# A deformable convolution on one core: calibrations moved forward at the head of the offsets' stage, and the first strip's offsets prepared one batch earlier

## The chip, the cores and the metric

The kernel runs on one core of one Trainium2 chip. The metric is device time in microseconds (us), lower is better. Before the change the median of three runs is 3069.17 us (3065.54 to 3071.71).

## The reference

The input is x of 4 images of 64x64 pixels with 256 channels, and a coarse map of 32x32 pixels with 256 channels. Cut to what matters:

```python
fine = group_norm(x)                       # 32 groups
coarse_up = resize(coarse, 64x64, 'bilinear')
attn = sigmoid(mean(fine) @ attend_w)
fine_cal = (fine * (attn + 1)) @ select_w
align = concat([fine_cal, coarse_up * 2]) @ offset_w
om = conv3x3(align, om_w) + om_b           # 216 channels: 8 groups x 9 taps x (y, x, mask)
val = bilinear samples of coarse_up at base + offsets, times sigmoid(mask)
out = x + relu(einsum('kc,kcf->f', val, dcn_w) + dcn_b) + fine_cal
```

## The kernel before

The program has three stages that follow one another; each engine runs a list of instructions written out by hand, and semaphores order the engines against one another.

**First stage** (`statistics_and_weights`): the statistics of x, and the offset weights merged with the 3x3 weights. It leaves tiles that the second stage still reads: among them `att` (the attention weights), `gmean`, `st`, `rim_raw` and `first_row`.

**Second stage** (`offsets_and_calibration`): 32 batches of 512 pixels (8 rows of an image), numbered g = 0 to 31, with 8 to an image. For one batch PE (TensorE) does these steps:

- `turn_x(g)` (L696): 8 transposes of the loaded x tile `xchunk` into the two `cal` banks. ACT (ScalarE) copies them to `xs` (`keep_x`, L825); DVE (VectorE) scales them to `xn` (`normalise`, L950).
- `calibrate(g)` (L716): 8 products of 512 columns into `cal`. ACT copies them to `slab` (`keep_slab`, L832), DVE adds x (`add_x`, L982) and sets the halo rows (`halo`). The next `turn_x` needs the `cal` banks free, so it waits for `add_x`.
- DVE combines rows of `slab` into four tiles j = 0 to 3 (`mix_rows`: L1011 makes `mix`, L1007 the remainder), and ACT makes the leading part of each in between (`keep_fine`, L841). `mix_rows(g)` needs the halo of batch g + 1.
- `convolve(g, o)` (L772) for o = 0 and 1: 72 products of 256 columns each, 18 for each j. The coarse image's share are `coarse_groups(u, o, dy)` (L747): for each dy in 0 to 2, 12 products and 6 products into three `zb` banks, which ACT empties (`keep_groups`, L870 and L872).
- DVE upsamples those sums (`upsample_rows` L1046, `smooth_columns` L1067) and adds the products (`add_products`, L1083 to L1092) into `omT` (its tile is named `shared` in the rows), which SP stores to `om_d` (L643).

In a batch PE goes `calibrate(g + 2)`, `convolve(g, 0)`, one set of coarse groups (54 products), `turn_x(g + 3)`, `convolve(g, 1)`. Ahead of the first batch stands an opening in which batches 0 to 2 are turned and 0 and 1 calibrated between the coarse groups of the first unit. The last two batches have no coarse groups, no turn and no calibration left.

The order of the opening on PE, and `convolve`'s wait:

```python
coarse_groups(0, 0, 0, range(1, 3))
calibrate(0, 0)
coarse_groups(0, 0, 1, range(0, 1))
turn_x(1, 1)
coarse_groups(0, 0, 1, range(1, 3))
calibrate(1, 1)
turn_coarse(1)
turn_x(2, 2)
...
w(pe, "fine_lo", 4 * (g + 1))        # in convolve: all four tiles of the batch
```

**Third stage** (`sample_and_project`): the image in strips of rows; samples are taken with products of weight tiles (L1240, L1246, L1268) and projected (L1663). The first strip's offsets are prepared in the second stage, by the helpers of `strip_steps`: SP loads them (`load_offsets`, 18 DMAs, L119), PE turns them (4 transposes, L124), ACT copies them and takes the sigmoid (L129, L138), and DVE works out the positions (10 operations, L153 to L161, and one product, L1129). This is done in the batch for which `prepares(g)` is true. Its tiles lie in the two `xchunk` tiles, through which x itself is loaded, so the load waits until the last `turn_x`. When the second stage ends, DVE works out a flag (far, row, worst, L1136 to L1143), for which all engines wait at the head of the third.

Of the kernel before, what the change touches and what calls it, by code (L numbers as in the profile page):

```python
# [83 lines left out]
def strip_steps(nc, sem, chunk, tables, ident, om_d):  # L84

    om_s = chunk[0][0:TAPC * 5, 0:512].rearrange("c (t h x) -> c t h x", t=2, h=2)
    om = chunk[0][:, 512:512 + 2 * NOM].rearrange("p (x c) -> p x c", x=2)
    quad = lambda i: chunk[1][:, 4 * GK * i:4 * GK * (i + 1)].rearrange("p (t x k) -> p t x k", t=2, x=2)
    pair = lambda i: chunk[1][:, 2 * GK * i:2 * GK * (i + 1)].rearrange("p (x k) -> p x k", x=2)
    pos, lo = quad(0), quad(1)  # L90
    mask, coef = pair(4), [pair(5), pair(6)]
    hi = chunk[0][:, 512:512 + 4 * GK].rearrange("p (t x k) -> p t x k", t=2, x=2)
# [73 lines left out]
def statistics_and_weights(nc, block, sem, lasting, x, coarse, attend_w, select_w, om_w, om_b, offset_w, ident_d, gmean_d, coords_d, ident, tables,  # L166
# [9 lines left out]
    with ExitStack() as ctx:  # L176
        sb = lambda name, shape, dt=f32: ctx.enter_context(nc.sbuf_tensor(name, shape, dt))
        gmean = lasting("gmean", [128, 128])
        att = lasting("att", [128, CH, C])
# [3 lines left out]
                      lasting("first_row", [HC, C]), lasting("rim_raw", [128, 2, C]), lasting("omb", [OMC, 2]),  # L183
# [3 lines left out]
        st = lasting("st", [128, CH, B, SB, 6])  # L187
# [36 lines left out]
        @block.sync  # L224
        def _(sp):
            sp.dma_start(ident[:], ident_d).then_inc(w_loaded, 16)
            sp.dma_start(ow[:], offset_w.rearrange("(i p) m -> p i m", p=128)).then_inc(w_loaded, 16)
            for n in range(NBUF):
                sp.dma_start(chunk[n][:], x_v[n]).then_inc(x_loaded[n], 16)
            sp.dma_start(omw[:], om_w.rearrange("u v (m p) o -> p (u v) m o", p=128)).then_inc(omw_loaded, 16)  # L230
            sp.dma_start(gmean[:], gmean_d).then_inc(consts, 16)
            sp.dma_start(att[:], attend_w.rearrange("(h p) f -> p h f", p=128)).then_inc(consts, 16)
# [110 lines left out]
        def _(act):  # L343
            pixels = coarse.rearrange("b h w c -> (b h w) c")
            act.dma_start(early.first_row[:], pixels[0:HC]).then_inc(early.loaded, 16)
# [112 lines left out]
        def group_means(pe):  # L458
            pe.wait_ge(consts, 32)
            pe.wait_ge(chain, 1)  # L460
            nc.tensor.matmul(small[:, 0:8], gmean[:], mv[:, :, :, 0].rearrange("p h b -> p (h b)"),
                             start=True, stop=True).then_inc(gm_done, 1)

        def group_variances(pe):
            pe.wait_ge(chain, 5)
            nc.tensor.matmul(small[:, 8:16], gmean[:], flat(var), start=True, stop=True).then_inc(gv_done, 1)
# [51 lines left out]
def offsets_and_calibration(nc, block, sem, ended, counted, early, gate, x, coarse, cpad, wf, wc, scale, shift, om_d, r_d, flag, shared, chunks, strip, tables):  # L518
# [12 lines left out]
    with ExitStack() as ctx:  # L531
        sb = lambda name, shape, dt=f32: ctx.enter_context(nc.sbuf_tensor(name, shape, dt))
        ident, sel, cs, omb32, cT, rim_c = early.ident, early.sel, early.cs, early.omb32, early.cT, early.rim_c
        chunk = [t[:].rearrange("p (t c) -> p t c", t=4) for t in chunks]
# [35 lines left out]
        def prepares(g):  # L570

            return isinstance(g, int) and g == NS - 3
# [47 lines left out]
        def _(sp):  # L620
# [47 lines left out]
            def batch(b):  # L668
                for n in range(SB):
# [18 lines left out]
        def _(pe):  # L688
# [70 lines left out]
            def convolve(g, i, o):  # L759
                w(pe, "fine_lo", 4 * (g + 1))  # L760
# [6 lines left out]
                for j in range(4):  # L767
                    k = 0
# [17 lines left out]
            coarse_groups(0, 0, 0, range(1, 3))  # L786
            calibrate(0, 0)
            coarse_groups(0, 0, 1, range(0, 1))
            turn_x(1, 1)
            coarse_groups(0, 0, 1, range(1, 3))  # L790
            calibrate(1, 1)
            turn_coarse(1)
            turn_x(2, 2)

            def batch(b):
                for n in range(SB):
# [4 lines left out]
                    calibrate(g + 2, n + 2)  # L801
                    convolve(g, n, 0)
# [15 lines left out]
        def _(act):  # L818
# [124 lines left out]
        def _(dve):  # L943
# [962 lines left out]
def conv_preact(nc, x, coarse, attend_w, select_w, offset_w, om_w, om_b, dcn_w, dcn_b, ident, gmean, coords, out):  # L1906
# [3 lines left out]
    with nc.sbuf_tensor("flag", [1, 1], i32) as flag, ExitStack() as sems, ExitStack() as kept, nc.Block() as block:  # L1910
        first, second, third = (lambda name, stage=stage: sems.enter_context(nc.semaphore(f"{stage}_{name}")) for stage in "abc")
        keep = lambda name, shape: kept.enter_context(nc.sbuf_tensor(name, shape, f32))
        id128, shared, chunks = keep("ident", [128, 128]), keep("shared", [128, 2 * BLK * 128]), [keep(f"xchunk{i}", [128, 4 * C]) for i in range(2)]
# [3 lines left out]
        strip = strip_steps(nc, third, chunks, tables, id128, om_d)  # L1917
        with ExitStack() as ctx:
            wf, wc = ([ctx.enter_context(nc.sbuf_tensor(f"{name}{q}", [128, CH, rows, 3, NOM], f32r)) for q in range(2)]
                      for name, rows in (("wf", 4), ("wc", 3)))  # L1920
# [3 lines left out]
                                                        offset_w, ident, gmean, coords, id128, tables, wf, wc, scale, shift)  # L1924
            ended, stored = offsets_and_calibration(nc, block, second, ended, counted, early, gate, x, coarse, cpad, wf, wc, scale, shift, om_d, r_d, flag, shared,
                                                    chunks, strip, tables)
# [43 lines left out]
```

## Time and profile before

| | us |
|---|---|
| median of three runs | 3069.17 |
| lowest, highest | 3065.54, 3071.71 |
| the profiled execution, its own time | 3072.08 |
| its span in the trace | 3070.3 |
| PE busy | 2980.7 |
| DVE busy | 2492.7 |
| ACT busy | 1490.4 |
| mean granted clock of PE | 0.985 |

The first stage ends at about 134 us of the span, the second at about 1107 us, and the third fills the rest. A granted clock of 1.00 is 2.4 GHz, of 0.50 it is 1.2 GHz.

### The profile page before, as it was taken

How to read it: one execution, taken by the hardware profiler on the slowest of the kernel's cores; microseconds unless marked ns; L12 is line 12 of the kernel's file. 1: busy time of each engine (PE TensorE's matmuls, PEld its weight loads, DVE VectorE, ACT ScalarE, POOL GpSimd, SP SyncE). 2: the span in 40 equal slices, each digit the busy share in tenths (PEclk: the TensorE clock that was granted, in tenths of full speed). 3: DMA queues.
4: the chain of work that ended last, by engine and by line, in shares of the span. 5: the costliest groups of instructions: out<-in, count | busy, mean ns of one | idle time of the engine just before them, and what ended most of it. 6: DMA issues, size and time to landing. Idle time of an engine off the chain costs nothing.

```text
span 3070.3 us, 85063 instructions
## 1 busy us (share of the span) xinstructions
PE 2980.7 (97%) x33798; PEld 2617.2 (85%) x33798; DVE 2492.7 (81%) x4298; ACT 1490.4 (49%) x2776; POOL 249.6 (8%) x453
## 2 busy tenths in 40 slices
PE   6999999999999959999999999999999999999999
PEld 6889999989999947888888888888888888888887
DVE  4678888878888898888888888888888888888881
ACT  0132222222222136666666666666666666666662
POOL 2000000000000011010001101001010101101010
PEclk8999999999999979999999999999999999999999
DMA  6333333323233242222322233432222322232221
GB/s 208 125 136 47 63 74 59 63 45 67 51 57 56 35 66 49 66 59 66 82 56 67 58 65 59 83 64 57 66 58 65 79 64 63 57 66 59 65 64 52
DMA packets 451839, 210.17 MB, mean 68 GB/s; under 512 B 230980, under 2 KB 446420, under 8 KB 451284
## 3 DMA queue, kind: packets, MB, share of 16 engines
q1 hardware_dynamic: 422976, 159.66, 27.1%
q10 hardware_dynamic: 23484, 27.78, 2.8%
q0 software_dynamic: 4992, 17.31, 1.6%
q8 instruction: 274, 4.49, 0.6%
q14 instruction: 113, 0.93, 0.1%
HBM read 104.73 MB, written 55.23 MB: 52 GB/s over the span
## 4 chain that ended last, share of the span: by engine, by line
PE 94%; DVE 3%; DMA 1%; issue 1%; ACT 0%; SPq 0%; POOL 0%; ACTq 0%; POOLq 0%; DVEq 0%
PE eb L1663 34%; PE conv L772 18%; PE tb L1246 16%; PE vb L1268 10%; PE zb L747 7%; PE cal L716 4%; PE wps L256 2%; PE eb L1281 1%; PE cal L696 1%; PE tb L124 1%; DMA omw<-in_L_conv_om_w 1%; DVE wt L1240 1%; PE xps L316 1%; DVE st L416 0%; PE zb L772 0%
## 5 line engine op out<-in xcount | busy, mean ns | idle before, releaser
L1663 PE MATMUL eb<-val,wd 128*128 128x256 f32 (+1 forms) x4680 | 1218.4, 384 | 2.9 <-POOL gate L1459 2.9
L1251 ACT COPY wtT<-tb 128x512 f32<-128x512 f32 x1152 | 666.4, 585 | 623.4 <-PE tb L1246 621.8
L1663 PEld LDWEIGHTS eb<-val,wd 128*128 128x128 f32 x4680 | 793.8, 190 | 123.5 <-issue 59.8
L1246 PE MATMUL tb<-ident,wt 128*128 128x128 f32 x4608 | 696.0, 274 | 23.2 <-DVE wt L1240 20.4
L1240 DVE TENSOR_TENSOR wt<-taps_all 128x768 f32<-128x768 f32 x768 | 698.7, 951 | 24.0 <-PE tb L1246 21.6
L1246 PEld LDWEIGHTS tb<-ident,wt 128*128 128x128 f32 x4608 | 571.2, 141 | 132.4 <-DVE wt L1240 23.5
L772 PE MATMUL conv<-fine,wf 128*108 128x256 f32 x4464 | 570.4, 288 | 9.0 <-DVE fine L1007 6.5
L772 PEld LDWEIGHTS conv<-fine,wf 128*108 128x108 f32 x4464 | 550.0, 173 | 24.9 <-issue 17.4
L1621 DVE COPY val<-vb 128x432 f32<-128x432 f32 (+1 forms) x384 | 212.8, 554 | 257.6 <-PE vb L1268 257.4
L747 PE MATMUL zb<-cT,wc 128*108 128x272 f32 (+1 forms) x1728 | 234.5, 295 | 0.0
L747 PEld LDWEIGHTS zb<-cT,wc 128*108 128x108 f32 x1728 | 229.5, 174 | 0.5 <-issue 0.5
L872 ACT COPY z<-zb 108x238 f32<-108x238 f32 (+2 forms) x192 | 55.2, 325 | 349.8 <-PE zb L747 349.8
L1523 ACT COPY val<-vb 128x432 f32<-128x432 f32 (+1 forms) x384 | 201.0, 523 | 19.7 <-PE vb L1268 8.3
L1437 POOL COPY val<-val 128x12 f32<-128x12 f32 x256 | 101.2, 427 | 1322.0 <-ACT val L1523 886.6
L1046 DVE SCALAR_TENSOR_TENSOR part<-z,part 108x544 f32<-108x544 f32 (+2 forms) x304 | 177.5, 632 | 4.4
L1223 DVE SCALAR_TENSOR_TENSOR taps_all<-taps_all 128x1152 f32<-128x1152 f32 x128 | 173.0, 1352 | 3.9 <-ACT taps_all L1219 3.9
L1214 ACT ACTIVATE taps_all<-taps_all 128x1152 f32<-128x1152 f32 x128 | 150.4, 1175 | 37.9 <-DVE taps_all L1209 37.9
L1219 ACT ACTIVATE taps_all<-taps_all,k 128x1152 f32<-128x1152 f32 x128 | 161.7, 1263 | 0.1
L1268 PE MATMUL vb<-wtT,win 64*32 64x144 f32 x8192 | 157.8, 286 | 3.3 <-DVE val L1621 2.3
L1268 PE MATMUL vb<-wtT,shared 64*32 64x144 f32 x8192 | 158.2, 286 | 2.2 <-issue 2.2
L1007 DVE TENSOR_TENSOR fine<-mix,fine 128x528 fp32r<-128x528 f32 x128 | 90.2, 705 | 86.4 <-ACT fine L841 83.6
L1268 PEld LDWEIGHTS vb<-wtT,win 64*32 64x32 f32 x8192 | 119.7, 105 | 25.6 <-issue 25.0
(161 smaller groups left out, 2568.9 us busy)
## 6 DMA issues: line engine op xcount, KB each, us to landing
val<-val SPq DMA_DIRECT2D x128, 396.0 KB, 3.8
xchunk<-om_d SPq DMA_DIRECT2D x1152, 12.0 KB
chunk<-in_x SPq DMA_DIRECT2D x32, 512.0 KB, 5.6
xchunk<-in_x SPq DMA_DIRECT2D x32, 512.0 KB, 4.1
r_d<-r POOLq DMA_DIRECT2D x32, 512.0 KB, 3.2
rt<-r_d SPq DMA_DIRECT2D x63, 256.0 KB, 4.4
out<-ot ACTq DMA_DIRECT2D x63, 256.0 KB, 2.1
om_d<-shared SPq DMA_DIRECT2D x64, 216.0 KB
```

The source lines that it names most:

```text
L747: last = nc.tensor.matmul(bank[0:OMC, 0:m * cols].rearrange("p (y x) -> p y x", y=m), wc[wp][:, h, dy, dx, OMC * o:OMC * (o + 1)], cT[i % ...
L772: last = nc.tensor.matmul(product(g, o, j), wf[wp][:, h, j, dx, OMC * o:OMC * (o + 1)], fine[i % 2][ip][:, j, h, :, dx:dx + W], start=(k = ...
L1046: last = nc.vector.scalar_tensor_tensor(out=pr(t, at, m), in0=zr(dy, place, m), scalar=factor, in1=add_to, op0=ALU.mult, op1=ALU.add)
L1219: nc.scalar.activation(tap[q], tap[q], ACT.Identity, bias=k34[:], scale=-0.5).then_inc(chain, 1)
L1223: nc.vector.scalar_tensor_tensor(out=tap[q], in0=tap[q], scalar=0.5, in1=tap[q], op0=ALU.mult, op1=ALU.max).then_inc(chain, 1)
L1240: return nc.vector.tensor_tensor(wt[b][:, PER * d:PER * (d + 1), WQ * u:WQ * (u + 1)].rearrange("p k (a b) -> p k a b", a=WIN), of_rows(0) ...
L1246: last = nc.tensor.transpose(tb[b][:, 128 * j:128 * j + 128], wt[half][:, 4 * i + j, :], ident[:])
L1251: return nc.scalar.copy(dst, src) if e == "act" else nc.vector.tensor_copy(dst, src)
L1268: last = nc.tensor.matmul(bank_of(u, v)[32 * c:32 * c + 32, :, :, at:at + 4], win[part, window(j), 32 * c:32 * c + 32], weights[:, c, :, : ...
L1523: nc.scalar.copy(val[:, 0, :, 6 * p + 2:6 * p + 6, x:x + values.shape[3]], values).then_inc(sems["kept_near"], 1)
L1621: nc.vector.tensor_copy(val[:, 1, :, 6 * p + 2:6 * p + 6, x:x + values.shape[3]], values).then_inc(sems["kept_far"], 1)
L1663: done = nc.tensor.matmul(eb[q][:, 256 * fo:256 * fo + rows], wd[:, half, k, 128 * fo:128 * fo + 128], val[:, half, k, at:at + rows // W, ...
```

## The change

Five things are changed.

- The strip's tiles move out of `xchunk` into two tiles `held`, which stay for the whole program; in the first stage `att`, `rim_raw`, `st`, `gmean` and `first_row` lie in them. `xchunk` becomes a tile of the second stage.
- SP loads the first strip's offsets in its round for g = 30, ahead of the store of batch 26, instead of behind the whole loop.
- `prepares(g)` is true for g = 28 instead of g = 29, so the transposes on PE, the copy and the sigmoid on ACT and the eleven operations on DVE each come one batch earlier.
- `convolve` waits for each tile j in turn (only for o = 0) instead of for all four at its start.
- The opening is reordered on PE, ACT and DVE, and in batch 0 `convolve(0, 0)` goes ahead of `calibrate(2)`.

```diff
-def strip_steps(nc, sem, chunk, tables, ident, om_d):
+def strip_steps(nc, sem, held, ident, om_d):
...
-        gmean = lasting("gmean", [128, 128])
-        att = lasting("att", [128, CH, C])
+        att = held[0][:, 0:512].rearrange("p (h f) -> p h f", h=CH)
+        rim_raw = held[0][:, 512:1024].rearrange("p (e f) -> p e f", e=2)
+        st = held[1][:, 0:6 * CH * NS].rearrange("p (h b n k) -> p h b n k", h=CH, b=B, k=6)
+        gmean = held[1][:, 384:512]
+        first_row = held[1][0:HC, 512:768]
...
-        chunk = [t[:].rearrange("p (t c) -> p t c", t=4) for t in chunks]
+        chunk = [sb(f"xchunk{i}", [128, 4, C]) for i in range(2)]
...
-            return isinstance(g, int) and g == NS - 3
+            return isinstance(g, int) and g == NS - 4
...
+                    if isinstance(g, int) and g == NS - 2:
+                        strip.load_offsets(sp, 0, True, strip.sems["om_loaded"])
                     store_offsets(b + (n - BEHIND) // SB, (n - BEHIND) % SB)
             loop(sp, batch)
-            w(sp, "x_turned", 2 * NS)
-            strip.load_offsets(sp, 0, True, strip.sems["om_loaded"])
...
             def convolve(g, i, o):
-                w(pe, "fine_lo", 4 * (g + 1))
...
                 for j in range(4):
+                    if o == 0:
+                        w(pe, "fine_lo", 4 * g + j + 1)
...
             gate.attention(pe)
-            coarse_groups(0, 0, 0, range(1, 3))
+            coarse_groups(0, 0, 0, range(1, 2))
             calibrate(0, 0)
+            coarse_groups(0, 0, 0, range(2, 3))
+            turn_x(1, 1)
             coarse_groups(0, 0, 1, range(0, 1))
-            turn_x(1, 1)
-            coarse_groups(0, 0, 1, range(1, 3))
             calibrate(1, 1)
             turn_coarse(1)
+            coarse_groups(0, 0, 1, range(1, 3))
             turn_x(2, 2)
...
-                    calibrate(g + 2, n + 2)
-                    convolve(g, n, 0)
+                    if isinstance(g, int) and g == 0:
+                        convolve(g, n, 0)
+                        calibrate(g + 2, n + 2)
+                    else:
+                        calibrate(g + 2, n + 2)
+                        convolve(g, n, 0)
...
             gate.gating(act)
-            keep_groups(0, 0, 0, range(1, 3))
+            keep_groups(0, 0, 0, range(1, 2))
             act.wait_ge(s["cleared"], CLEARED)
             keep_slab(0, 0)
+            keep_groups(0, 0, 0, range(2, 3))
+            keep_x(1, 1)
             keep_groups(0, 0, 1, range(0, 1))
-            keep_x(1, 1)
-            keep_groups(0, 0, 1, range(1, 3))
             keep_slab(1, 1)
+            keep_groups(0, 0, 1, range(1, 2))
+            keep_fine(0, 0)
+            keep_groups(0, 0, 1, range(2, 3))
             split_coarse(1, 1)
             keep_x(2, 2)
             pad_rows(act, coarse, cpad, s["rows_padded"])
-            keep_fine(0, 0)
...
             halo(1, 1)
+            mix_rows(0, 0)
             rest_of_coarse(1, 1)
             normalise(2, 2, 0)
-            mix_rows(0, 0)
```

On PE, from the opening's second calibration to the first convolution (`turned` is the bank of the coarse rows, and `conv` with `fine` is the convolution), before:

```order
L716 MATMUL cal<-xn,sel 128x512 [waits b_xn_done]
L716 MATMUL cal<-xn,sel 128x512 x3
L707 MATMUL turned<-ident,cs 128x128 [waits a_c_lo,b_c_ready]
L707 MATMUL turned<-ident,cs 128x128 x3
L696 MATMUL cal<-ident,xchunk 128x128 [waits b_r_done,b_x_ready0]
L696 MATMUL cal<-ident,xchunk 128x128 x3
L696 MATMUL cal<-ident,xchunk 128x128 [waits b_r_done]
L696 MATMUL cal<-ident,xchunk 128x128 x3
L716 MATMUL cal<-xn,sel 128x512 [waits b_xn_done]
L716 MATMUL cal<-xn,sel 128x512 x3
L772 MATMUL conv<-fine_0,wf 108x256 [waits b_fine_lo]
```

and now, from the turn of batch 2:

```order
L698 MATMUL cal<-ident,xchunk 128x128 [waits b_r_done,b_x_ready0]
L698 MATMUL cal<-ident,xchunk 128x128 x3
L698 MATMUL cal<-ident,xchunk 128x128 [waits b_r_done]
L698 MATMUL cal<-ident,xchunk 128x128 x3
L775 MATMUL conv<-fine_0,wf 108x256 [waits b_fine_lo]
L775 MATMUL conv<-fine_0,wf 108x256 x5
L775 MATMUL conv<-fine_1,wf 108x256 x6
L775 MATMUL conv<-fine_0,wf 108x256 x6
L775 MATMUL conv<-fine_0,wf 108x256 [waits b_fine_lo]
```

The calibration of batch 2 no longer stands between the turn and the convolution, 36 coarse products stand between the second calibration and the turn instead, and each 18 products of the convolution have a wait of their own.

On ACT, in the opening (`z` are coarse groups kept, `cT` the split coarse rows, `cpad` the DMAs of the padded coarse image), before:

```order
L832 COPY slab<-cal 128x8x64 x2
L872 COPY z<-zb 108x306 x2
L825 COPY xs<-cal 128x512 x2
L870 ACTIVATE z<-zb,omb 108x306 x2
L872 COPY z<-zb 108x306 x2
L832 COPY slab<-cal 128x8x64 x2
L854 CAST cT_0<-turned 128x16x32
L855 CAST cT_0<-turned 128x16x2
L825 COPY xs<-cal 128x512 x2
L57 DMA cpad<-in_L_conv_coarse 32x8192 x4
L59 DMA cpad<-in_L_conv_coarse 4x3x8192
L59 DMA cpad<-in_L_conv_coarse 4x7x8192
```

and now, from the second calibration's copy:

```order
L840 COPY slab<-cal 128x8x64 x2
L878 ACTIVATE z<-zb,omb 108x306 x2
L849 CAST fine_0<-mix 128x528 x4
L880 COPY z<-zb 108x306 x2
L862 CAST cT_0<-turned 128x16x32
L863 CAST cT_0<-turned 128x16x2
L833 COPY xs<-cal 128x512 x2
L57 DMA cpad<-in_L_conv_coarse 32x8192 x4
```

The four casts of batch 0 (`fine_0<-mix`) stood behind the six DMAs of `cpad`; now they stand ahead of them, of the split of the coarse rows and of the copy of batch 2.

On DVE, the eleven operations of the first strip (named `xchunk` before, `held` now) stood behind the last sums of batch 29:

```order
L1087 TENSOR_TENSOR part<-part,conv 108x4x64
L1092 TENSOR_TENSOR shared<-part,conv 108x4x64 x2
L153 TENSOR_TENSOR xchunk<-xchunk,base_y 128x2x36
L154 TENSOR_TENSOR xchunk<-xchunk,base_x 128x2x36
...
L1129 TENSOR_TENSOR xchunk<-xchunk 128x144
L973 TENSOR_TENSOR z<-z,rim 108x6x7x2
L973 TENSOR_TENSOR z<-z,rim 108x6x2
```

and now they stand behind those of batch 28:

```order
L1097 TENSOR_TENSOR part<-part,conv 108x4x64
L1102 TENSOR_TENSOR shared<-part,conv 108x4x64 x2
L153 TENSOR_TENSOR held<-held,base_y 128x2x36
L154 TENSOR_TENSOR held<-held,base_x 128x2x36
...
L1139 TENSOR_TENSOR held<-held 128x144
L1056 SCALAR_TENSOR_TENSOR part<-z 108x544 x2
```

The same operations now precede the upsampling of batch 29, not that of batch 30.

## Rows read from the trace of the kernel before

**Rows 1.** The page: the chain by engine, and the weight loads of the convolution

```profile
PE 94%; DVE 3%; DMA 1%; issue 1%; ACT 0%; SPq 0%; POOL 0%; ACTq 0%; POOLq 0%; DVEq 0%
...
L772 PEld LDWEIGHTS conv<-fine,wf 128*108 128x108 f32 x4464 | 550.0, 173 | 24.9 <-issue 17.4
```

**Rows 2.** Windows: busy us of PE, PEld, DVE, ACT, POOL; then granted clock

```profile
171.00:174.00 3.00, 2.22 (x3) 1.18 (x4) 1.97 (x4) 0.00 (x0) 0.00 (x0) 0.55 0.99 264
...
500.00:600.00 100.00, 100.00 (x748) 93.95 (x747) 85.52 (x152) 24.66 (x59) 2.46 (x4) 1.00 0.29 51
...
1081.00:1084.00 3.00, 2.56 (x12) 2.57 (x13) 2.93 (x7) 0.00 (x0) 0.00 (x0) 0.50 0.00 0
```

**Rows 3.** The chain that ended last, two pieces of the steady stretch: start, us, what

```profile
828.11 8.77 PE conv L772 x72
836.88 7.08 PE zb L747 x54
```

**Rows 4.** Timeline of the opening: start, us, engine, line, operation, [idle before <-releaser]

```profile
146.80 5.53 PE L747 MATMUL zb<-cT,wc 128*108 128x306 f32 x36
...
148.44 1.00 DVE L950 TENSOR_SCALAR xn<-xs,scale,shift 128x512 f32<-128x512 f32 x2
...
164.41 3.60 PE L716 MATMUL cal<-xn,sel 128*128 128x512 f32 x8
...
168.28 0.60 PE L696 MATMUL cal<-ident,xchunk 128*128 128x128 f32 x4
...
168.53 0.61 ACT L854 CAST cT<-turned 128x512 fp32r<-128x512 f32 x1
...
171.78 5.15 PE L716 MATMUL cal<-xn,sel 128*128 128x512 f32 x8 [1.71 <-DVE xn L950]
...
174.34 1.16 ACT L841 CAST fine<-mix 128x528 fp32r<-128x528 f32 x2 [3.64 <-issue]
...
179.13 0.36 DVE L973 TENSOR_TENSOR z<-z,rim 108x108 f32<-108x108 f32 x1
...
179.27 9.00 PE L772 MATMUL conv<-fine,wf 128*108 128x256 f32 x72 [2.34 <-DVE fine L1007]
...
193.86 0.75 DVE L1092 TENSOR_TENSOR shared<-part,conv 108x256 f32<-108x256 f32 x2
...
196.00 9.02 PE L772 MATMUL conv<-fine,wf 128*108 128x256 f32 x72
```

**Rows 5.** Timeline of batches 26 to 31

```profile
961.95 15.00 SPq L643 DMA_DIRECT2D om_d<-shared  x16
...
1019.85 8.97 SPq L119 DMA_DIRECT2D xchunk<-om_d  x18
...
1028.63 0.42 DVE L1083 TENSOR_TENSOR part<-part,conv 108x256 f32<-108x256 f32 x1 [1.31 <-PE conv L772]
...
1044.93 0.75 DVE L1092 TENSOR_TENSOR shared<-part,conv 108x256 f32<-108x256 f32 x2
...
1047.71 0.54 PE L124 MATMUL turned<-ident,xchunk 120*128 120x120 f32 x4
...
1048.04 9.01 PE L772 MATMUL conv<-fine,wf 128*108 128x256 f32 x72
...
1057.09 0.42 DVE L1083 TENSOR_TENSOR part<-part,conv 108x256 f32<-108x256 f32 x1 [1.92 <-PE conv L772]
...
1059.33 0.23 DVE L153 TENSOR_TENSOR xchunk<-xchunk,base_y 128x72 f32<-128x72 f32 x1
...
1059.56 8.99 PE L772 MATMUL conv<-fine,wf 128*108 128x256 f32 x72 [2.51 <-DVE shared L1092]
...
1062.09 0.40 DVE L973 TENSOR_TENSOR z<-z,rim 108x84 f32<-108x84 f32 x2
...
1081.44 11.01 PE L772 MATMUL conv<-fine,wf 128*108 128x256 f32 x72 [4.12 <-DVE fine L1007]
...
1101.25 0.42 DVE L1083 TENSOR_TENSOR part<-part,zb 108x256 f32<-108x256 f32 x1 [1.47 <-PE zb L772]
```

More of the change, by code:

```diff
@@ L81 @@
 CONSTS = 16
-def strip_steps(nc, sem, chunk, tables, ident, om_d):
[L86 to L89, printed above, removed]
+def strip_steps(nc, sem, held, ident, om_d):
+    om_s = held[0][0:TAPC * 5, 0:512].rearrange("c (t h x) -> c t h x", t=2, h=2)
+    om = held[0][:, 512:512 + 2 * NOM].rearrange("p (x c) -> p x c", x=2)
+    quad = lambda i: held[1][:, 4 * GK * i:4 * GK * (i + 1)].rearrange("p (t x k) -> p t x k", t=2, x=2)
+    pair = lambda i: held[1][:, 2 * GK * i:2 * GK * (i + 1)].rearrange("p (x k) -> p x k", x=2)
     pos, lo = quad(0), quad(1)
     mask, coef = pair(4), [pair(5), pair(6)]
-    hi = chunk[0][:, 512:512 + 4 * GK].rearrange("p (t x k) -> p t x k", t=2, x=2)
+    hi = held[0][:, 512:512 + 4 * GK].rearrange("p (t x k) -> p t x k", t=2, x=2)
     consts = sem("consts2")
@@ L163, in strip_steps, with statistics_and_weights @@
     return Strip(om_s, om, pos, lo, mask, coef, consts, sems, wait, hold, load_offsets, turn_offsets, keep_offsets, sigmoid, positions)
-def statistics_and_weights(nc, block, sem, lasting, x, coarse, attend_w, select_w, om_w, om_b, offset_w, ident_d, gmean_d, coords_d, ident, tables,
+def statistics_and_weights(nc, block, sem, lasting, x, coarse, attend_w, select_w, om_w, om_b, offset_w, ident_d, gmean_d, coords_d, ident, tables, held,
                            wf, wc, scale, shift):
@@ L344, in _ @@
             pixels = coarse.rearrange("b h w c -> (b h w) c")
-            act.dma_start(early.first_row[:], pixels[0:HC]).then_inc(early.loaded, 16)
+            act.dma_start(early.first_row, pixels[0:HC]).then_inc(early.loaded, 16)
             for t in range(2):
@@ L460, in group_means @@
             pe.wait_ge(chain, 1)
-            nc.tensor.matmul(small[:, 0:8], gmean[:], mv[:, :, :, 0].rearrange("p h b -> p (h b)"),
+            nc.tensor.matmul(small[:, 0:8], gmean, mv[:, :, :, 0].rearrange("p h b -> p (h b)"),
                              start=True, stop=True).then_inc(gm_done, 1)
@@ L465, in group_variances @@
             pe.wait_ge(chain, 5)
-            nc.tensor.matmul(small[:, 8:16], gmean[:], flat(var), start=True, stop=True).then_inc(gv_done, 1)
+            nc.tensor.matmul(small[:, 8:16], gmean, flat(var), start=True, stop=True).then_inc(gv_done, 1)
         def attention(pe):
@@ L515, in statistics_and_weights, with offsets_and_calibration @@
         return [(merged_out, len(products)), (x_turned, 2 * NS)], (counted, 2 * NS), early, gate_steps
-def offsets_and_calibration(nc, block, sem, ended, counted, early, gate, x, coarse, cpad, wf, wc, scale, shift, om_d, r_d, flag, shared, chunks, strip, tables):
+def offsets_and_calibration(nc, block, sem, ended, counted, early, gate, x, coarse, cpad, wf, wc, scale, shift, om_d, r_d, flag, shared, strip, tables):
     NRING, TERMS = 16, 5
@@ L1912, in conv_preact @@
         keep = lambda name, shape: kept.enter_context(nc.sbuf_tensor(name, shape, f32))
-        id128, shared, chunks = keep("ident", [128, 128]), keep("shared", [128, 2 * BLK * 128]), [keep(f"xchunk{i}", [128, 4 * C]) for i in range(2)]
+        id128, shared, held = keep("ident", [128, 128]), keep("shared", [128, 2 * BLK * 128]), [keep(f"held{i}", [128, 4 * C]) for i in range(2)]
         tables = Tables(keep("base_y", [128, SI, NK]), keep("base_x", [128, 2, NK]), keep("ctr_y", [128, SI, WIN]),
@@ L1916, in conv_preact @@
                         keep("plain_x", [128, 2, NK]))
-        strip = strip_steps(nc, third, chunks, tables, id128, om_d)
+        strip = strip_steps(nc, third, held, id128, om_d)
         with ExitStack() as ctx:
@@ L1923, in conv_preact @@
             ended, counted, early, gate = statistics_and_weights(nc, block, first, lasting, x, coarse, attend_w, select_w, om_w, om_b,
-                                                        offset_w, ident, gmean, coords, id128, tables, wf, wc, scale, shift)
+                                                        offset_w, ident, gmean, coords, id128, tables, held, wf, wc, scale, shift)
             ended, stored = offsets_and_calibration(nc, block, second, ended, counted, early, gate, x, coarse, cpad, wf, wc, scale, shift, om_d, r_d, flag, shared,
-                                                    chunks, strip, tables)
+                                                    strip, tables)
         sample_and_project(nc, block, third, ended, stored, shared, strip, tables, id128, cpad, r_d, dcn_w, dcn_b, flag, out)
```

7 lines of the change are left out of this document (3 added, 4 removed).

## The prediction

> **What bounds the kernel now.** I read the page first: PE carries 94% of the chain that ended last, so only time in which PE stands still or runs slowly at a place of the chain can be won [rows 1]. The windows say where that is. In the middle of the second stage PE is busy for 100 of 100 us at a granted clock of 1.00, with DVE at 85.5 [rows 2]: there nothing is to be had, and what a batch gains ahead of that stretch is carried through it. The losses lie at its two ends. In the opening, calibration 2 waits 1.71 us for `xn` and then takes 5.15 us where the one before took 3.60, since the granted clock over 171 to 174 is 0.55, near the 1.2 GHz level; the first convolution waits 2.34 us more [rows 2, 4]. At the end PE waits 2.51 and 4.12 us, and the convolution behind the longer wait takes 11.01 us against 9.01, at a clock of 0.50 [rows 2, 5]. There the chain is DVE's: it works without a gap from 1057.09 up to a wait of 1.47 us ahead of its last sums at 1101.25 [rows 5]. The flag that opens the third stage hangs on those sums.
>
> **The opening.** PE's work from 146.80 to the turn of batch 2 at 168.28 is the same set of steps in another order, and it had no gap worth speaking of, so that turn still starts at 168.3 and is over at about 169.3. For no step to stall, each input must be there earlier. A set of 18 coarse products takes 2.7 us (half of the 5.53 for 36, less the overlap of the last). Calibration 0 can start after one set instead of two, at 149.5, and its `xn` is written from 148.44 to 149.44: just in time [rows 4]. Calibration 1 has two sets of 18 coarse products fewer ahead of it: 164.41 − 5.4 = 159.0 [rows 4]. Calibration 1's results, one set of 18 products behind them and the copies of that set on ACT then set the casts of batch 0: 159.0 + 3.5 for the calibration + 0.5 for the coarse turn + 2.7 for the set + about 0.8 for ACT's last copy = 166.5, where they stood at 174.34. In that row ACT idled for 3.64 us over issuing the DMAs of `cpad` [rows 4]; these now stand behind everything the opening needs, and the work that covers them is calibration 2, whose copy ACT needs at about 180. If that cover were gone, they would cost up to their 3.64 us.
>
> From the first cast to DVE's next step took 179.13 − 174.34 = 4.8 us, so all four tiles are there at 171.3, the first of them before 168.6 [rows 4]. The convolution, which waits tile by tile (18 products, about 2.2 us, each), therefore starts directly behind the turn, at 169.3, and never waits again. It ends at 178.1, calibration 2 at 181.5 (3.4 us at full clock), the 54 coarse products and a turn at 189.2 (before, 7.7 us lay between the end of one convolution at 188.3 and the start of the next at 196.00 [rows 4]). So PE alone could win 196.0 − 189.2 = 6.8 us.
>
> But convolution (0, 1) also needs DVE's first sums. After the four casts, done near 170.6, ACT has two coarse copies (no more than 0.5 us each, my estimate from the cast of 0.61), the split (0.61, and a small one of some 0.3) and the two copies of batch 2 (512 columns, so 0.6 each by the same row), to 173.5 or so; with `xn` (1.00) DVE starts its upsampling at 174.6 instead of 179.13, which is 4.5 us earlier [rows 4]. Its first sums ended at 193.86 + 0.75 = 194.6 and now end at 190.1, and the convolution starts at 190.2: **5.8 us earlier**. In the next steps DVE is no later than PE: it used to wait for ACT's casts, and those follow PE's turn, which moved by 6.8. The bounds: 6.8 us if DVE is quicker than I add up, 3.5 us if ACT's and DVE's hand-overs each cost some tenths more than I allow.
>
> **The waits in the convolution.** Each of the 32 batches has three waits more in the middle of PE's stream. Outside batches 0 and 31 the tiles are there long before. I take nothing for a wait that is already met: 54 coarse products with six waits took 7.08 us, or 131 ns each, against 122 ns in the convolution (8.77 us for 72) [rows 3], and columns alone (272 to 256) give 129. That leaves 15 ns a wait at most, 1.4 us for 96, as the upper bound.
>
> **The first strip, one batch earlier.** SP: 18 DMAs, 8.97 us of its queue, stood behind the last turn and now stand ahead of the store of batch 26: the row at 961.95 holds the stores of 25 and 26 with a wait between them, the first about 4 us of it, so the 18 DMAs go from 966 to 975 and delay the second by some 2.5 us [rows 5]. It must be out before DVE writes the same half of `omT` again in batch 28, some 40 us later, so it costs nothing; the loads themselves are needed by PE only in batch 28, later still. PE: four transposes, 0.54 us [rows 5], are added to batch 28 and taken from batch 29. ACT: a copy and two sigmoids, about 1.2 us with the hand-over, delay the copy of batch 31 and the casts of batch 29; DVE idles 1.31 us before its sums at 1028.63 [rows 5] and that covers it.
>
> DVE: the eleven operations take 1062.09 − 1059.33 = 2.76 us [rows 5]. Behind batch 28's sums they shift DVE's chain by 2.76 + 0.54 = 3.3 us. Two covers absorb part. The convolution at 1048.04 needs the sums that ended at 1044.93 + 0.75 = 1045.7, now 1049.0: PE starts it at 1049.05, 1.0 us late. DVE idled 1.92 us before 1057.09, so it arrives there at 1055.17 + 3.3 = 1058.5, which is 1.4 us later. From there the 2.76 us are gone, so everything up to the last sums comes 1.4 us earlier than it did. PE, with the tiles of batch 31 at hand one by one and no wait of 4.1 us, starts the convolution of 1081.44 at 1078.6 at full clock and ends the last one near 1096.3. DVE, ready at 1101.25 − 1.47 − 1.38 = 1098.4, no longer waits for it: **2.85 us earlier** [rows 5]. The bounds: 4.3 us (2.76 and 1.47, if the work were wholly hidden in batch 28), and 1.4 us, if the wait of 1.47 stays for another reason. What follows, the flag and the third stage, waits for these sums and moves as it is. Moving tiles between memory blocks moves no work.
>
> The convolution behind a wait of 2.51 us ran at its usual speed and the one behind 4.12 us did not [rows 5], so with the second gone I count the clock as kept. The Trainium skill says, in "TensorE: Matmul & The Clock Gate", Part 4: PE-mode transpose, that transposes don't count as a busy PE in the way products do. By that rule the turn ahead of the first convolution would not protect the clock if that convolution had to wait; in the order worked out above it doesn't wait. If the rule bit all the same, calibration 2's slow 1.6 us would move into the convolution, and the sum would be 3062.1.
>
> **The sum.** 5.8 + 2.85 = 8.65 us. Against the profiled execution (3072.08 us, span 3070.3) that makes 3063.4; this execution lies 2.9 us above the median of the runs, and against the median of 3069.17 the forecast is **3060.5 us**. A change of 0.2%, 6.1 us, is about what a measurement of this kernel can tell from none.
>
> **The rivals.**
>
> *The tail gives nothing.* The eleven operations have less cover in batch 28 than I think, and DVE ends as late as before. For it: PE waits for DVE in batch 29 in my own sum. Against it: the 1.92 us idle [rows 5]. Time 3069.2 − 5.8 = 3063.4, on the border of the same. Chance 0.12.
>
> *The opening is given back.* A head start is lost again when DVE, at 85% in the steady stretch, holds PE in the first batches. Against it: DVE waits for PE by 1.31 us in a batch [rows 5]. Time 3069.2 − 2.85 = 3066.3, the same. Chance 0.08.
>
> *The clock still falls.* PE's new waits (1.0 us, and about 2.8 us before batch 30) come close to the old ones. Both slow stretches then stay, 1.55 and 2.0 us: 3060.5 + 3.6 = 3064.1, the same. Chance 0.08. By the skill's sentence on transposes this would be likelier in the opening than at the end.
>
> *Slower: the waits break the overlap of weight loads.* A weight load takes 173 ns and lies beside the product before it [rows 1]. If each of the 96 new waits exposed one whole load, PE would lose 16.6 us on its bounding stretch: 3060.5 + 16.6 = 3077.1. It cancels the gain from 90 ns a wait on and makes it slower by over 0.2% from 154 ns on. Against it: the coarse products, whose waits in mid-stream leave 15 ns at most. Chance 0.05.
>
> *All waits vanish*, with 6.8 and 4.3 us: 3058.1. Chance 0.05.
>
> **How the numbers follow.** The forecast has the remaining 0.62. Its own bounds on the two terms reach from 3058 to about 3064.3; with the waits' 1.4 us and about 1.5 us for medians of few runs the range is 3056.5 to 3066.5, which takes in all but the slower rival and the ends of the others. Faster by over 0.2% is below 3063.0: nearly all of the forecast and of the last rival, and part of the first, 0.68. Slower is 0.05, the same 0.27.
>
> **What would show it.** In the opening of the new profile: calibration 2 behind the first convolution at 3.6 us, no wait of PE above 1 us between 146 and 190, the second convolution at 190, and at the start of the steady stretch each batch 5.8 us earlier. At the end: the eleven operations behind batch 28, a wait of about 1 us of PE before the convolution near 1043 (on the new clock), no wait of 4.1 us, and a flag 8.7 us earlier in all. Convolutions of more than 8.8 us in the steady stretch would show the slower rival. I am wrong if DVE, not PE, still ends the opening late, or if the last sums come within 1 us of the old place after taking off the opening's part.

## The result, and the profile after

The changed kernel takes 3054.56 us in the median of six runs (3051.28 to 3056.88), the kernel before 3069.14 us in six. The ratio is 0.9952 with a 95% interval of 0.994 to 0.9965, so 14.6 us less (10.7 to 18.4). The forecast was 8.65 us less, 3060.5, with a range that ended at 3056.5: the direction was right and the size was not. The profiled execution took 3054.4 us, its span is 3052.7.

The timeline of the changed kernel's opening, from the second stage's first products to the second convolution:

```profile
135.61 0.76 PE L733 MATMUL conv<-cT,wc 128*108 128x128 f32 x6
...
150.56 3.70 PE L718 MATMUL cal<-xn,sel 128*128 128x512 f32 x8
...
167.43 1.16 ACT L849 CAST fine<-mix 128x528 fp32r<-128x528 f32 x2
...
169.44 1.04 PE L698 MATMUL cal<-ident,xchunk 128*128 128x128 f32 x8
...
170.23 9.03 PE L775 MATMUL conv<-fine,wf 128*108 128x256 f32 x72
...
174.73 0.36 DVE L983 TENSOR_TENSOR z<-z,rim 108x108 f32<-108x108 f32 x1
...
179.10 3.60 PE L718 MATMUL cal<-xn,sel 128*128 128x512 f32 x8
...
189.46 0.75 DVE L1102 TENSOR_TENSOR shared<-part,conv 108x256 f32<-108x256 f32 x2
...
189.63 1.04 PE L698 MATMUL cal<-ident,xchunk 128*128 128x128 f32 x8
...
190.43 9.02 PE L775 MATMUL conv<-fine,wf 128*108 128x256 f32 x72
```

These rows answer to [rows 4]. The first stage ended a little later in this execution, so distances must be taken from the stage's first product, which is the row at 135.61 here and, in the trace of before, this one:

```profile
134.56 0.76 PE L731 MATMUL conv<-cT,wc 128*108 128x128 f32 x6
```

Before, the second convolution stood 196.00 − 134.56 = 61.4 us behind it, now 190.43 − 135.61 = 54.8: the opening gained 6.6 us. No step waits: the view of PE's waits from 135 to 200 us holds one entry of 0.2 us. Calibration 2 takes 3.60 us. DVE's first sums end at 189.46 + 0.75 = 190.21, and PE's turn of batch 3, begun at 189.63, runs until just before the second convolution. So PE's own list sets that start, with DVE 0.2 us ahead of it.

The stage's end, which answers to [rows 5]:

```profile
995.04 9.33 PE L775 MATMUL conv<-fine,wf 128*108 128x256 f32 x72
...
1021.55 0.42 DVE L1093 TENSOR_TENSOR part<-part,conv 108x256 f32<-108x256 f32 x1 [0.85 <-PE conv L775]
...
1041.24 9.01 PE L775 MATMUL conv<-fine,wf 128*108 128x256 f32 x72 [0.45 <-DVE shared L1102]
...
1042.56 0.71 DVE L1017 TENSOR_TENSOR fine<-mix,fine 128x528 fp32r<-128x528 f32 x1
...
1050.29 0.42 DVE L1093 TENSOR_TENSOR part<-part,conv 108x256 f32<-108x256 f32 x1 [2.37 <-PE conv L775]
...
1052.66 10.48 PE L775 MATMUL conv<-fine,wf 128*108 128x256 f32 x72 [2.42 <-DVE shared L1102]
...
1071.76 8.93 PE L775 MATMUL conv<-fine,wf 128*108 128x256 f32 x72
...
1090.14 0.41 DVE L1093 TENSOR_TENSOR part<-part,zb 108x256 f32<-108x256 f32 x1
...
1093.75 0.22 DVE L1146 TENSOR_REDUCE far<-ext 108x2 f32<-108x64 f32 x1
```

DVE's last sums at 1090.14 have no wait in front of them, and batch 31's convolution at 1071.76 neither waits nor runs slowly. From the first convolution of batch 28 (995.04) to the reduction `far`, which opens the flag, there are 98.7 us. In the trace of before the same distance runs from 1002.51 to the second of these rows:

```profile
1049.82 0.71 DVE L1007 TENSOR_TENSOR fine<-mix,fine 128x528 fp32r<-128x528 f32 x1 [2.90 <-ACT fine L841]
...
1104.87 0.22 DVE L1136 TENSOR_REDUCE far<-ext 108x2 f32<-108x64 f32 x1
```

That is 102.4 us, and in three further traces with the old end 101.7 to 101.9. The end gained 3.0 to 3.7 us. The first row is the counterpart of the one at 1042.56: in batch 29 DVE used to stand idle for 2.90 us behind ACT, which had the strip's copy and sigmoids ahead of its casts. With that work a batch earlier this idle time is gone.

The steady stretch is as it was. The window from 500 to 600 us of the changed kernel (columns as in [rows 2]) has PE full at full clock, and its whole convolutions are as long as before to within 0.02 us:

```profile
500.00:600.00 100.00, 100.00 (x749) 94.21 (x748) 82.68 (x147) 27.49 (x66) 2.91 (x4) 1.00 0.32 57
```

So the two ends of the stage give about 10 us of the 17.6 by which the two traces' spans differ. The rest lies where nothing was edited. Here is the last full strip of the third stage, first in the trace of before, then in that of the changed kernel:

```profile
3035.87 1.30 SPq L1356 DMA_DIRECT2D val<-val  x2
3037.22 7.87 SPq L1395 DMA_DIRECT2D rt<-r_d  x2
3043.43 1.26 POOL L1466 TENSOR_TENSOR res<-res,rt 128x512 f32<-128x512 f32 x1 [10.91 <-DMA rt<-r_d]
...
3044.75 0.66 PE L1281 MATMUL eb<-ident,res 128*128 128x128 f32 x4 [2.92 <-POOL res L1466]
...
3045.24 14.43 PE L1663 MATMUL eb<-val,wd 128*128 128x256 f32 x72
```

```profile
3021.93 1.30 SPq L1366 DMA_DIRECT2D val<-val  x2
3023.27 6.01 SPq L1405 DMA_DIRECT2D rt<-r_d  x2
3027.62 1.26 POOL L1476 TENSOR_TENSOR res<-res,rt 128x512 f32<-128x512 f32 x1 [9.04 <-DMA rt<-r_d]
...
3028.93 0.66 PE L1291 MATMUL eb<-ident,res 128*128 128x128 f32 x4 [1.05 <-POOL res L1476]
...
3029.43 12.74 PE L1673 MATMUL eb<-val,wd 128*128 128x256 f32 x72
```

POOL adds r to the result and waits for the load `rt<-r_d`. Before, the load reached it 6.2 us after its issue; now 4.35. PE waits for POOL 2.92 us against 1.05, and behind the longer wait its next 72 products take 14.43 us against 12.74, with the granted clock at 0.57 over 3045 to 3049. Together that is 1.87 + 1.69 = 3.6 us. What remains, about 4 us in this pair of traces, is two stalls of 1.4 us in the third stage and 1.9 us where PE's loop returns in the second, less 1.1 us by which the first stage is longer.

### The profile page after: what moved, and what is told of

Same layout as the page of the kernel before. It is cut to its first block, busy times and chain, and to the rows that moved or that the text cites. A ratio compares the mean times of both kernels' runs of the same rounds, so it can differ in the third digit from the quotient of the medians.

```text
span 3052.7 us, 85073 instructions
## 1 busy us (share of the span) xinstructions
PE 2974.9 (97%) x33798; PEld 2615.6 (86%) x33798; DVE 2493.2 (82%) x4298; ACT 1491.2 (49%) x2776; POOL 249.8 (8%) x453
## 4 chain that ended last, share of the span: by engine, by line
PE 62%; DVE 2%; issue 0%; POOL 0%; DMA 0%; ACT 0%; SPq 0%; POOLq 0%; DVEq 0%
PE eb L1673 34%; PE tb L1256 16%; PE vb L1278 10%; PE eb L1291 1%; PE tb L124 1%; DVE wt L1250 1%; DVE part L1056 0%; DMA rt<-r_d 0%; DVE taps_all L1236 0%; DVE taps_all L1233 0%; DVE part L1077 0%; DVE taps_all L1219 0%; DVE val L1631 0%; POOL val L1447 0%; POOL res L1476 0%
```

## The experiments

Each comes with the runs of the kernel before on the same chip. Two distances are read from each trace: "opening" is from the stage's first product to the second convolution (61.4 before, 54.8 changed), "end" is from batch 28's first convolution to `far`.

**The same kernels again.** No edit.

> The kernel before, unchanged, for a second profile. Between the two traces 17.6 us of span went: 6.6 in the opening, 3.7 at the stage's end, and the rest where the change edits nothing (1.9 at the second stage's return of the loop, 1.36 at each of two stalls in the third stage, 3.6 at the last load of r, less 1.1 in the first stage). Theory A (these places vary from execution to execution): at least two of the four differ here from the first profile of the same kernel, and the ratio is within 0.1% of 1. Theory B (they belong to the program): the stall of 3.3 us before the last projections, both stalls of 1.36 us and the slow calibration of 6.8 us at the loop's return stand here as before.

Measured: 3068.5 us (11 runs), ratio 1.0002 (0.9993 to 1.0011). In the second trace the opening is 61.5 and the end 101.7. The stalls of 1.4 us at two places are gone and the loop's return is 1.7 us shorter, but POOL's wait for r is the same to 0.01 us (10.92), and so is PE's (2.93). So most of what lies outside the edit varies from one execution to the next, and the wait for r does not: it belongs to the program. Neither theory, chance (A) or program (B), holds for all four places.

> The changed kernel, unchanged, for a second profile and a closer ratio. Theory A: its time is 10 to 12 us under the kernel before in the median, and the places above look different from its own first profile. Theory B: 14 to 15 us under it, and the places look as in its first profile.

Measured: 3055.22 us (5 runs), ratio 0.995 (0.9936 to 0.9964), 15 us. Opening 54.8, end 98.7, POOL's wait for r 9.05. The three numbers of the first trace stand again.

**One half of the change at a time.** The opening with the waits tile by tile, without the strip:

```diff
-            return isinstance(g, int) and g == NS - 4
+            return isinstance(g, int) and g == NS - 3
...
-                    if isinstance(g, int) and g == NS - 2:
-                        strip.load_offsets(sp, 0, True, strip.sems["om_loaded"])
...
+            w(sp, "x_turned", 2 * NS)
+            strip.load_offsets(sp, 0, True, strip.sems["om_loaded"])
```

> The changed kernel with the first strip put back (prepared in batch 29, loaded behind the loop; its tiles stay in the held ones). It keeps the opening and the waits tile by tile. Theory A: 6.6 us from the opening, and at the end the convolution of batch 31 may start by its first tile instead of its fourth and runs at full clock, which lets DVE's last sums go without their wait: 1.5 more, 8 us in all. Theory B adds 3 to 4 us to that, 11 to 12 in all.

Measured: 3056.44 us (5 runs), ratio 0.9958 (0.9945 to 0.9972), 11.9 us by the medians. Opening 54.8, end 100.8, and POOL's wait for r is the short one (9.00).

The other half keeps the strip's move and puts back the old opening and this:

```diff
             def convolve(g, i, o):
+                w(pe, "fine_lo", 4 * (g + 1))
...
-                    if o == 0:
-                        w(pe, "fine_lo", 4 * g + j + 1)
```

> The kernel before with the strip's tiles moved and its work one batch earlier, but the old opening and the old wait for four tiles. Theory A: DVE's chain gets 2.8 us shorter behind batch 29 and loses its wait of 1.5 only in part, since the convolution of batch 31 still waits for four tiles: 2 to 3 us in all. Theory B: up to 4 us more than that. If the work is not hidden in batch 28 at all, no gain.

Measured: 3066.76 us (11 runs), ratio 0.9992 (0.9983 to 1.0001). Opening 61.5, end 98.8, POOL's wait for r 10.91, the long one. The strip alone gives the whole 3 us of the end in the trace; the timing shows 2.5 us with an interval that just takes in zero. The waits tile by tile add nothing to the end once the strip is moved. And the long wait for r goes with the old opening or the old waits, not with the strip. But the clock's part of its price does not come with it each time:

```profile
3033.20 1.26 POOL L1468 TENSOR_TENSOR res<-res,rt 128x512 f32<-128x512 f32 x1 [10.91 <-DMA rt<-r_d]
...
3034.52 0.66 PE L1283 MATMUL eb<-ident,res 128*128 128x128 f32 x4 [2.92 <-POOL res L1468]
...
3035.01 12.74 PE L1665 MATMUL eb<-val,wd 128*128 128x256 f32 x72
```

PE waits the same 2.92 us here, and its 72 products take 12.74 us, as in the changed kernel. In all, four traces have the long wait: behind it these products took 14.43 us in two, 13.78 in one and 12.74 in this one. So the place costs 1.87 us in each of them, and from nothing to 1.7 us more by the clock.

**Which of the two, the opening or the waits?** The kernel before, with four more waits in the first convolution of a batch that are always met, since the old one stays ahead of them:

```diff
                 for j in range(4):
+                    if o == 0:
+                        w(pe, "fine_lo", 4 * g + j + 1)
                     k = 0
```

> The kernel before with the change's three extra waits in each convolution, while its own wait for all four tiles stays, so that the new ones are always met: nothing is reordered, only PE's program gets other instructions. Theory L (layout): the stall of 3.3 us near the end of the third stage comes from a 16 KB fetch of instructions that falls on the last big load of r, and PE's instruction count sets where it falls; here that stall shrinks to 1.4 us and the time falls by 3 to 4 us. Theory O (opening): the stall went because of the new opening or by chance; here it stays 3.3 us and the time is within 1 us. If met waits cost PE anything, the steady stretch grows, by up to 1.4 us.

Measured: 3065.65 us (11 runs), ratio 0.9993 (0.9984 to 1.0002), 2.1 us with an interval from 4.9 less to 0.6 more. The trace shows what the timing leaves open: opening 61.7, end 101.8, both as before, and the wait for r is short:

```profile
3035.82 1.26 POOL L1468 TENSOR_TENSOR res<-res,rt 128x512 f32<-128x512 f32 x1 [9.06 <-DMA rt<-r_d]
...
3037.14 0.66 PE L1283 MATMUL eb<-ident,res 128*128 128x128 f32 x4 [1.08 <-POOL res L1468]
```

Nothing that this program does is new except for waits that never hold anything, so it is the changed list of instructions of PE that took the long wait away. The pages count the instructions: 85063 or 85064 in the traces with the long wait, 85128 here, and 85072 or 85073 in the kernels that wait tile by tile. Theory L goes on to say why; its other half is the reverse edit.

```diff
             def convolve(g, i, o):
+                w(pe, "fine_lo", 4 * (g + 1))
...
-                    if o == 0:
-                        w(pe, "fine_lo", 4 * g + j + 1)
```

> The changed kernel with the old wait for all four tiles. The first convolution starts 1 to 2 us later and the opening loses 1 to 1.5 us; the end of the stage loses under 1 us. Theory L: PE's program is as long as in the kernel before, the stall of 3.3 us is back, and the kernel is about 5 us slower than the changed one, 8 to 9 us under the kernel before. Theory O: no stall, 12 us under it.

Measured: 3060.29 us (11 runs), ratio 0.9974 (0.9965 to 0.9983), 8 us. The stall is back, with the new opening and the new strip in place. The view of DMA queues and issues shows it. First this kernel, from the issue of the load of r to POOL's start, with the load's landing time in the last row:

```profile
q8 instruction: 1, 0.02, 0.9%
...
val<-val SPq DMA_DIRECT2D x1, 396.0 KB, 6.1
rt<-r_d SPq DMA_DIRECT2D x1, 256.0 KB, 6.1
```

and the changed kernel over the same piece of work, where the queue q8 has no row:

```profile
q1 hardware_dynamic: 1840, 1.07, 79.8%
...
val<-val SPq DMA_DIRECT2D x1, 396.0 KB, 4.1
rt<-r_d SPq DMA_DIRECT2D x1, 256.0 KB, 4.2
```

One packet of instructions falls within the load, and both transfers under way land in 6.1 instead of 4.2 us. The other traces with the old waits alone and this load at its old place, two of before and that of the strip alone, have that packet and 6.1 us; the seven with the new waits and the load there have none and 4.1 to 4.3. At other places a packet does far less: of the loads of r elsewhere in the 13 traces, 109 have a packet of q8 within them and land in 4.55 us in the median, 723 have none and land in 4.32, and the longest of either kind took 5.8. What is special here may be the copy of 396 KB that the load follows within 1 us; that, and how a packet that itself takes 0.95 us delays both by 1.9, is not shown.

In this experiment the opening is 58.4 us, 3.6 more than in the changed kernel, where I had expected 1 to 1.5:

```profile
172.67 10.47 PE L774 MATMUL conv<-fine,wf 128*108 128x256 f32 x72 [1.89 <-DVE fine L1016]
```

The convolution waits 1.9 us for the last tile and then takes 10.47 us instead of 9.03, its clock at 0.50 over 174 to 177. I had left out the clock, which cost 1.4 us on top of a start that is 2.1 us later.

**The waits tile by tile alone**, on the kernel before:

```diff
             def convolve(g, i, o):
-                w(pe, "fine_lo", 4 * (g + 1))
...
                 for j in range(4):
+                    if o == 0:
+                        w(pe, "fine_lo", 4 * g + j + 1)
```

> The kernel before with the convolution waiting tile by tile and nothing else. The first convolution starts some 2 us earlier, but the second stays with DVE's sums, so the opening gains nothing. At the end the convolution of batch 31 starts 2 to 3 us earlier, and DVE loses its wait of 1.5 us ahead of the last sums: 1.5 us. Theory L: 3.6 more at the last load of r, 5 us in all. Theory O: 1.5 in all.

Measured: 3060.38 us (11 runs), ratio 0.9977 (0.9968 to 0.9986), 7.1 us. Opening 60.2, end 100.8, POOL's wait for r 9.05. That is 1.2 and about 1.1 us at the two ends and up to 3.6 at the load of r: up to half of what this edit gives comes from the place that it doesn't touch. For the opening I had expected nothing, since the second convolution would stay with DVE's sums. But in the kernel before those sums ended at 193.86 + 0.75 = 194.6, for a start at 196.00: PE's own list came last. Here PE is early enough to wait 0.85 us for them.

**Is it the load's lateness?** The kernel before with the load issued one step earlier on SP:

```diff
+                load_rest(ST - 2)
                 duplicate_rows(ST, 0)
-                for s in range(ST - 2, ST + 1):
+                for s in range(ST - 1, ST + 1):
                     load_rest(s)
```

> The kernel before with the load of r for the strip before last issued ahead of the last copy of halo rows instead of behind it. If the end's stall is the lateness of this load, as both theories take it, the wait of POOL for it and PE's stall of 3.3 us go, and the full clock with it: 3.5 to 4.5 us less. If the stall has another cause, it stays and the time is the same.

Measured: 3063.09 us (11 runs), ratio 0.9989 (0.998 to 0.9998), 3.4 us (0.6 to 6.1). POOL now waits for ACT alone, and PE's row has no wait:

```profile
3030.98 1.26 POOL L1467 TENSOR_TENSOR res<-res,rt 128x512 f32<-128x512 f32 x1 [4.22 <-ACT res L1275]
...
3035.91 0.60 PE L1281 MATMUL eb<-ident,res 128*128 128x128 f32 x4
```

The same edit on the changed kernel:

> The changed kernel with the load of r for the strip before last issued ahead of the last halo copy. Here that load costs PE a wait of 1.05 us and no clock, since no fetch of instructions falls on it: 1 to 2 us less than the changed kernel, and 14 to 16 under the kernel before. If moving the load only shifts the wait to the halo copy, no gain.

Measured: 3057.22 us (5 runs), ratio 0.9955 (0.9942 to 0.9969), against 0.995 for the changed kernel itself. PE's wait of 1.05 us is gone from the trace, and nothing of it can be told in the time. No version beat the changed kernel.

**The parts of the opening.** First the DMAs of the padding ahead of the casts, on the changed kernel:

```diff
             keep_groups(0, 0, 1, range(1, 2))
+            pad_rows(act, coarse, cpad, s["rows_padded"])
             keep_fine(0, 0)
...
-            pad_rows(act, coarse, cpad, s["rows_padded"])
```

> The changed kernel with the six DMAs that pad the coarse image put back ahead of ACT's four casts of batch 0. By the prediction they delay the casts by up to 3.6 us (ACT idled that long over issuing them), and the first convolution with them: 2 to 3.6 us slower than the changed kernel, more if PE's wait lets its clock fall. If issuing them runs beside ACT's other work, as the changed kernel's trace suggests (four of them lie between 171.2 and 174.3 us while ACT copies), less than 1.5 us.

Measured: 3056.08 us (5 runs), ratio 0.9953 (0.9939 to 0.9967), near the changed kernel's 0.995. The profiled execution was the slowest of its five (3062.05), and in it the mechanism is plain:

```profile
167.00 2.68 ACTq L57 DMA_DIRECT2D cpad<-in_L_conv_coarse  x4
...
171.17 1.16 ACT L849 CAST fine<-mix 128x528 fp32r<-128x528 f32 x2 [3.64 <-issue]
...
172.60 10.49 PE L775 MATMUL conv<-fine,wf 128*108 128x256 f32 x72 [2.14 <-DVE fine L1017]
```

ACT idles 3.64 us, exactly as before the change, and the opening is 58.7 us. The four executions that weren't profiled lie at 3054.9 to 3057. The trace shows a price of 3.9 us and the times do not: how often it is paid stays open.

Then calibration 2 ahead of the first convolution:

```diff
-                    if isinstance(g, int) and g == 0:
-                        convolve(g, n, 0)
-                        calibrate(g + 2, n + 2)
-                    else:
-                        calibrate(g + 2, n + 2)
-                        convolve(g, n, 0)
+                    calibrate(g + 2, n + 2)
+                    convolve(g, n, 0)
```

> The changed kernel with calibration 2 again ahead of the first convolution. Its input is ready only about 4 us after the turn, so PE would wait about 5 us with its clock falling: the second convolution comes 3 to 5 us later than in the changed kernel. If DVE's sums are what the second convolution waits for in any case, under 1 us.

Measured: 3064.48 us (11 runs), ratio 0.998 (0.9971 to 0.9989). The opening is 62.2 us, 7.4 more than in the changed kernel and more than in the kernel before:

```profile
175.20 6.46 PE L718 MATMUL cal<-xn,sel 128*128 128x512 f32 x8 [4.38 <-DVE xn L956]
```

PE waits 4.38 us and the calibration then takes 6.46 instead of 3.60. The wait was forecast well; its clock was named, but "3 to 5" was too little for both, as the slow calibration alone costs 2.9 us. Without this one swap the reordered opening is worth nothing in the trace.

## Why the prediction missed

**What bounds the kernel**: right. The steady stretch carries through what the opening gains. The second convolution of the first batch comes 5.57 us earlier in the two traces as they stand, and all convolutions up to the loop's return 5.58 to 5.63.

**The opening**: right in its order of steps, the term too small, and the limit is the other one. 5.8 was forecast, within 3.5 to 6.8, and 6.6 came. The prediction took DVE's sums as what holds the second convolution, 1 us behind PE's own limit of 6.8. But DVE's list between the casts and the upsampling was mis-sized: DVE starts the upsampling 174.73 − 135.61 = 39.1 us into the stage, where it was 44.6, so 5.5 earlier instead of 4.5. Its sums then end 0.2 us before the convolution starts, and PE's turn is what ends last. The casts begin at 167.43, which is 31.8 us into the stage, for 31.9 forecast.

**The waits**: free, as taken. The kernel with only met waits has the same steady stretch: its convolutions from 500 to 600 us take 9.01 to 9.35 us, as before. The slower rival is refuted. (In the code the second convolution of a batch loses its wait, so a batch gets two more, not three.)

**The strip**: 2.85 us forecast, about 3 measured, and that it comes so close is luck, since both parts of the sum are off. The first was 1.38 us, by which DVE reaches its last sums earlier. It reaches them 95.10 us behind batch 28's first convolution (1090.14 − 995.04) instead of 97.27 (1101.25 − 1.47 − 1002.51), so 2.2 us earlier. The prediction counted DVE's idle time of 1.92 us in batch 29 as the only cover there; it left out the 2.90 us that DVE stood behind ACT in the same batch, which went with the strip's work. So it takes up the sums behind that idle time (1050.29 in the new rows) only 0.7 us later, not 1.4. The second part was the wait of 1.47 us ahead of the last sums. In three further traces with the old end it is 0.8 to 0.95 us, as the convolution behind batch 31's wait took 10.3 to 10.5 us there and not 11.01.

**The clock rival** came true at one of its two places, without a price: behind the wait of 2.42 us before batch 30 the convolution took 10.48 us, with a granted clock of 0.69 over 1053 to 1056, and 10.49 in the second trace. "With the second gone I count the clock as kept" was wrong there. DVE, not PE, sets the end: it is 98.7 us in each of the five traces with the new strip and the new waits, and three of these have 9.02 or 9.03 us at this place. The sentence of the Trainium skill that I set against the opening ("TensorE: Matmul & The Clock Gate", Part 4: PE-mode transpose, transposes don't count as a busy PE in the same way) can be held against all 13 traces. Nine of them have a PE wait of 1.71 to 4.38 us behind the turn of batch 2, and in all nine the next group ran slowly (the calibration 5.15 to 6.46 us instead of 3.60, the convolution 10.47 and 10.49 instead of 9.03). The wait of 2.41 to 2.51 us before batch 30, behind a convolution, is in all 13, and the next convolution was slow in five (10.44 to 10.49) and at full speed in eight (8.99 to 9.03). The traces agree with that sentence, but the two places differ in more than the transposes, and no edit separates them.

**"What follows, the flag and the third stage ... moves as it is"**: this is the step that failed. The third stage did not move as it is. The waits tile by tile alter PE's list of instructions, and with it the moment at which a 16 KB packet of instructions is moved among the data. Before, one such packet fell on the load of r for the last full strip, whose lateness nothing hides. That was worth 3.6 us in the traces of before (1.87 of waiting, 1.69 of clock), and 5.8 + 2.85 + 3.6 is 12.3; with the two terms at their measured sizes the sum is 13.3, for 14.6 measured. The term that stood at nothing is thus the largest part of the miss; the opening adds 0.8 us. Shown by experiment: extra waits without a function remove the long wait, putting the old wait back into the changed kernel brings it back, and loading r earlier removes it without them. Not shown: that the packet is what delays the load. It lies in the load in each of the four traces with 6.1 us and in none of the seven with 4.2, but no edit moves it alone. That it is part of PE's own program is inferred too, from its being the only list that those edits alter. What lies between 13.3 and 14.6 is within the interval of the ratio.

A range for that is hard to give from the old trace alone, but its rows had the warning: POOL's wait for a DMA late in the third stage, ahead of a PE wait and a stretch at half clock, on the chain.

## What to carry over

Read the whole chain for waits that hang on a single transfer, also where the change edits nothing: an edit that only changes an engine's list of instructions can make a transfer that nothing hides faster or slower, far from the edit. When part of a gain comes from such a place, an edit without function that only adds the instructions tells it apart; here it is up to a quarter of the gain. And in an opening, order the steps by when their inputs can be there: a calibration ahead of its input cost 4.4 us of waiting and 2.9 us of clock.

## What I had not expected of the hardware

With a 16 KB packet of the instruction queue within it, a load of 256 KB that follows a copy of 396 KB at once landed in 6.1 us, and without in 4.2; elsewhere such a packet went with 4.55 us in the median against 4.32. Behind eight transposes a PE wait of 1.7 us was followed by a slow calibration (5.15 to 5.40 us instead of 3.60) in each of the six traces that have it, while a wait of 2.51 us behind a convolution was followed by a fast one (8.99 us) in one execution of the kernel before and by a slow one (10.44 us) in the other. The return of PE's loop in the second stage leaves the engine idle in every trace, for 2.7 to 5.3 us, and by other amounts in two executions of the same kernel (3.33 and 3.89 us in the changed one).
